# One pool of eight PSUM banks with named banks, and a new order of parts, in a two-layer attention and feed-forward kernel

## What was changed

The two rings go. One PSUM tensor spans all eight banks, and each word of the tensor list names its bank as `part/tile@bank`; a double-bank part takes that bank and the next. A part waits for the readers of whichever parts last had its banks. All five lists get a new order. The semaphores for the rows of maxima (`mrowsA`, `mrowsC`) become one for even and one for odd tiles. The fillers move: 88 become 71, of which 49 lie at parts of tiles 13 to 15, where 15 did. The input tiles X/2 to X/15 are loaded at the head of the sync list, and VectorE's statistics A0 of all tiles come ahead of its first A2.

```diff
-SMALL_RING, BIG_RING = 4, 2
+BANKS = 8
...
     "sync": """
-        K/0 A1/0 X/2 A1r/0 V/0 A1/1 X/3 A1r/1 S2/0 V/1 C0/0 A1/2 X/4 K/1 A3/0 Kr/1 C2.1/0 A3/1 C2r.1/0 A1r/2 A1/3
...
+        C0/0 C0/1 X/2 V/0 V/1 X/3 X/4 X/5 X/6 K/0 X/7 X/8 X/9 X/10 X/11 X/12 X/13 X/14 X/15 A1/0 A1r/0 A1/1 C0/2 C0/3
+        A1r/1 S2/0 K/1 A1/2 A3/0 Kr/1 A1/3 C2.1/0 A3/1 C2r.1/0 A1r/2 V/2 C2.1/1 C2r.1/1 A1r/3 K/2 V/3 A1/4 Kr/2 A3/2
...
     "tensor": """
-        A1/0 A1/1 S1.0/0 S1.1/0 A2.0/0 A2.1/0 A1/2 A2.2/0 A2.3/0 A2.0/1 A2.1/1 A2.2/1 A2.3/1 C2.1/0 A3/0 S2.0/0
-        S2.1/0 A4.0/0 A3/1 A1/3 A4.1/0 A4.2/0 A4.3/0 A5.0/0 A4.0/1 A5.1/0 A4.1/1 A6.0/0 A6.1/0 A4.2/1 A2.0/2 A1/4
...
-        B5.0/14 B5.1/14 D2/11 D4/10 C4.0/13 C4.1/13 B5.2/14 B1/15 C6.1/12 B6/14 C5/13 B2/15 B3/15 C1/14 B4/15 D3/11
-        B5.0/15 B5.1/15 C7/12 C6.0/13 D4/11 C6.1/13 C2.0/14 B5.2/15 C8/12 C2.1/14 B6/15 C9/12 C7/13 C10/12 C2.1/15
-        C8/13 C1/15 C9/13 C2.0/15 C10/13 D1/12 D2/12 C4.0/14 C4.1/14 D1/13 D2/13 C5/14 C4.0/15 C4.1/15 C6.0/14 D3/12
-        C6.1/14 C5/15 D4/12 D3/13 C7/14 C6.0/15 C6.1/15 C8/14 D4/13 C9/14 C10/14 C7/15 C8/15 C9/15 C10/15 D1/14
-        D2/14 D1/15 D2/15 D3/14 D4/14 D3/15 D4/15
+        A1/0@0 A1/1@0 C2.1/0@0 C2.1/1@1 S1.0/0@2 A2.0/0@4 A2.1/0@6 A2.2/0@0 A1/2@4 S1.1/0 A2.3/0@6 A2.0/1@0 A1/3@4
+        A3/0@5 A2.1/1@2 A2.2/1@6 A2.3/1@4 A4.0/0@0 A4.1/0@2 A4.2/0@6 A4.3/0@4 A3/1@2 A5.0/0@0 A5.1/0@1 A4.0/1@4
...
+        B5.1/15@2 C1/14@3 C10/11@6 C4.0/13@0 C4.1/13@2 C2.0/14@4 B5.2/15@5 C6.0/12@0 C6.1/12@6 D4/9@4 D3/10@5 B6/15@0
+        C5/13@1 C7/12@2 C2.1/14@3 D4/10@2 C8/12@0 D1/11@1 C6.0/13@6 C6.1/13@2 D2/11@4 C9/12@0 C1/15@1 C10/12@0
+        C2.0/15@1 C7/13@0 C2.1/15@2 C8/13@3 C4.0/14@0 C4.1/14@4 D1/12@2 C9/13@3 D3/11@6 D2/12@2 C10/13@7 D4/11@6
+        C5/14@0 C6.0/14@2 C4.0/15@4 C4.1/15@6 C6.1/14@0 D1/13@4 D3/12@5 D2/13@2 C5/15@4 D4/12@5 C7/14@4 C6.0/15@0
+        C6.1/15@2 C8/14@4 C9/14@5 D3/13@4 C10/14@5 C7/15@0 D4/13@1 C8/15@0 C9/15@1 C10/15@0 D1/14@1 D2/14@2 D1/15@0
+        D2/15@2 D3/14@0 D4/14@0 D3/15@0 D4/15@0
         """,
     "scalar": """
-        W.0/0 A0/0 A1/0 A0/1 S1.0/0 S1.1/0 A1/1 Kr/0 W.1/0 W.2/0 A0/2 A1/2 W.3/0 S2.0/0 S2.1/0 A3/0 A0/3 C2.1/0
...
+        W.5/0 W.2/0 A0/0 W.4/0 W.0/0 A1/0 W.3/0 W.1/0 Kr/0 A0/1 A0/2 A1/1 S1.0/0 C2.1/0 A0/3 C2.1/1 S1.1/0 A1/2 A0/4
...
     "vector": """
-        A0/0 K/0 A0/1 A0/2 S1.0/0 A2.0/0 SF.0/0 A2.1/0 A0/3 A2.2/0 A2.3/0 A2.0/1 A2.1/1 SF.1/0 A2.2/1 A2.3/1 A0/4
-        S2.0/0 SF.0/1 SF.1/1 A6.0/0 A6.1/0 B0/0 A2.0/2 A0/5 A2.1/2 A2.2/2 A2.3/2 A6.0/1 B2/0 A6.1/1 B3/0 B0/1 A2.0/3
...
+        A0/0 A0/1 K/0 A0/2 A0/3 A0/4 A0/5 A0/6 A0/7 A0/8 A0/9 A0/10 A0/11 A0/12 A0/13 A0/14 A0/15 A2.0/0 A2.1/0 A2.2/0
+        A2.3/0 S1.0/0 A2.0/1 A2.1/1 A2.2/1 A2.3/1 SF.0/0 SF.1/0 A6.0/0 A6.1/0 A2.0/2 B0/0 A2.1/2 A2.2/2 A2.3/2 A6.0/1
...
 FILL = """
-    A1/1:4 S1.0/0:3 A2.0/0:22 A2.2/0:3 A2.3/0:3 A2.0/1:6 A2.2/1:3 A2.3/1:3 S2.0/0:4 A4.0/0:3 A5.0/0:4 A4.0/1:6
-    A6.0/0:3 A2.0/2:3 A2.2/2:3 C9/15:3 D2/14:1 D1/15:2 D3/14:5 D4/14:4
+    A2.0/1:7 A4.0/0:9 A5.0/0:6 C6.0/14:10 C6.0/15:4 C9/14:4 D3/13:7 D1/15:12 D2/15:3 D3/14:9
     """


@@ -226,7 +235,7 @@
 def parsed(text):

     for word in text.split():
-        part, _, tile = word.partition("/")
+        part, _, tile = word.partition("@")[0].partition("/")
         yield part, int(tile)


@@ -234,19 +243,25 @@
 FILLERS = {(part, int(tile)): int(n) for part, tile, n in (word.replace(":", "/").split("/") for word in FILL.split())}


-def ring_uses(which, size):
-
-
-    at, order = {}, []
-    for tile, part in ((tile, part) for part, tile in PROGRAM["tensor"]):
-        if part in PARTS and PARTS[part][0] == which:
-            at[tile, part] = (len(order), order[-size] if len(order) >= size else None)
-            order.append((tile, part))
-    return at
+def bank_uses():
+
+
+    uses, owner, turns = {}, [None] * BANKS, [0] * BANKS
+    for word in PROGRAMS["tensor"].split():
+        name, at, bank = word.partition("@")
+        if at:
+            part, _, tile = name.partition("/")
+            key, b = (int(tile), part), int(bank)
+            span = range(b, b + 1 + PARTS[part][0])
+            uses[key] = (b, turns[b], list(dict.fromkeys(owner[i] for i in span if owner[i])))
+            turns[b] += 1
+            for i in span:
+                owner[i] = key
+    return uses


 def build(nc, a, out, TILES):
-    uses = [ring_uses(w, size) for w, size in enumerate((SMALL_RING, BIG_RING))]
+    uses = bank_uses()


     parts_kA = nc.dram_tensor("parts_kA", (TILES // KCHUNK, 2, KROWS, J0 * KCHUNK * P), BF16).ap()
@@ -262,10 +277,8 @@
             return ctx.enter_context(nc.semaphore(name))


-        big = [ctx.enter_context(nc.psum_tensor(f"big{i}", [P, 2 * BANK], F32)) for i in range(BIG_RING)]
-        small = [ctx.enter_context(nc.psum_tensor(f"small{i}", [P, BANK], F32)) for i in range(SMALL_RING)]
-        rings = (small, big)
-        full = [[sem(f"{name}{i}_full") for i in range(len(ring))] for name, ring in zip(("small", "big"), rings)]
+        psum = ctx.enter_context(nc.psum_tensor("banks", [P, BANKS * BANK], F32))
+        full = [sem(f"bank{i}_full") for i in range(BANKS)]


         ident = sb("ident", [P, P])
@@ -401,36 +414,34 @@
                 self.eng.wait_ge(S[f"{name}{t % 2}"], 16 * times * (t // 2 + 1))


+            def view(self, part):
+                bank = uses[self.tile, part][0]
+                return psum[:, bank * BANK:(bank + 1 + PARTS[part][0]) * BANK], full[bank]
+
+
             def fill(self):
-                which = PARTS[self.part][0]
-                use, prior = uses[which][self.tile, self.part]
-                if prior is not None:
-                    tile, p = prior
+                for tile, p in uses[self.tile, self.part][2]:
                     _, name, per_tile, k = PARTS[p]
                     self.eng.wait_ge(S[name], tile * per_tile + k)
-                b = use % len(rings[which])
+                ps, ready = self.view(self.part)
                 for _ in range(FILLERS.get((self.part, self.tile), 0)):
-                    nc.tensor.matmul(rings[which][b][:, 0:BANK], onesb[:], onesb[:].unsqueeze(1).broadcast_to([P, BANK // P, P]),
+                    nc.tensor.matmul(ps[:, 0:BANK], onesb[:], onesb[:].unsqueeze(1).broadcast_to([P, BANK // P, P]),
                                      start=True, stop=True)
-                return rings[which][b], full[which][b]
+                return ps, ready


             def read(self):
-                which = PARTS[self.part][0]
-                use, size = uses[which][self.tile, self.part][0], len(rings[which])
-                self.eng.wait_ge(full[which][use % size], use // size + 1)
-                return rings[which][use % size]
-
-
-            def seen(self):
-                which = PARTS[self.part][0]
-                return rings[which][uses[which][self.tile, self.part][0] % len(rings[which])]
+                bank, turn, _ = uses[self.tile, self.part]
+                self.eng.wait_ge(full[bank], turn + 1)
+                return self.view(self.part)[0]
+
+
+            def seen(self, part=None):
+                return self.view(part or self.part)[0]


             def go_on(self, part):
-                which = PARTS[part][0]
-                b = uses[which][self.tile, part][0] % len(rings[which])
-                return rings[which][b], full[which][b]
+                return self.view(part)

...
-                    sp.dma_start(QA[u][row:row + 2, :, :], mTA[u][c * H0:(c + 1) * H0, :]).then_inc(S["mrowsA"], 16)
+                    sp.dma_start(QA[u][row:row + 2, :, :], mTA[u][c * H0:(c + 1) * H0, :]).then_inc(S[f"mrowsA{u}"], 16)
...
-                    s.wait("mrowsA", t, 32)
+                    s.landed("mrowsA", t, 2)
```

More of the change, by code:

```diff
@@ new lines @@
+        V/7 C5/1 C0/4 C2.0/2 C2.1/2 C2r.0/2 C2.0/3 C2r.1/2 C2r.0/3 A3/6 C0/5 C2.1/3 C5/2 C2r.1/3 A1/8 A1r/8 A3/7 A1/9
+        V/8 C5/3 C2.0/4 D4/0 C0/6 C2r.0/4 C2.1/4 C2r.1/4 C0/7 C2.1/5 C5/4 D4/1 C2r.1/5 C2.0/5 C2r.0/5 A1/10 A1r/9 A3/8
+        C0/8 C2.1/6 C5/5 C2.0/6 C2r.1/6 V/9 C2r.0/6 A1/11 D4/2 A3/9 A1r/10 C0/9 C2.1/7 D4/3 C2r.1/7 V/10 A1/12 C5/6
+        A1r/11 A3/10 D4/4 V/11 C2.0/7 D4/5 C2r.0/7 C0/10 C2.1/8 A1/13 C2r.1/8 C5/7 A1r/12 A3/11 C2.0/8 C2r.0/8 V/12
+        C0/11 C2.1/9 A1r/13 C2r.1/9 C5/8 V/13 A1/14 C2.0/9 C2r.0/9 A1/15 A3/12 C0/12 D4/6 C2.1/10 C2r.1/10 C2.0/10
@@ L98 @@
+        C2r.0/10 A1r/14 D4/7 V/14 C5/9 A3/13 C5/10 C0/13 C2.1/11 C2r.1/11 C2.0/11 C2r.0/11 A3/14 D4/8 C0/14 C2.1/12
+        A1r/15 C2r.1/12 V/15 C5/11 C2.0/12 C2r.0/12 A3/15 C0/15 C2.1/13 C2r.1/13 C2.0/13 C2r.0/13 C5/12 C2.0/14 D4/9
+        C2r.0/14 C5/13 C2.1/14 D4/10 C2r.1/14 C2.0/15 C2.1/15 C2r.0/15 C2r.1/15 C5/14 D4/11 C5/15 D4/12 D4/13 D4/14
+        D4/15
         """,
     "tensor": """
-        A1/0 A1/1 S1.0/0 S1.1/0 A2.0/0 A2.1/0 A1/2 A2.2/0 A2.3/0 A2.0/1 A2.1/1 A2.2/1 A2.3/1 C2.1/0 A3/0 S2.0/0
@@ new lines @@
```

(91 more changed lines are left out.)

129 lines of the change are left out of this document (21 added, 108 removed), and 1 row of the table S.

## What the kernel has to compute

```python
x = x + _L0_xattn_ref(_layernorm(x), ctx_512, ctx_512)      # stage A: 32 query heads of 8, 8 key heads
x = x + _L0_ffn_ref(_layernorm(x), ...)                     # stage B: 8 experts of 128, the best 2 of them, and a shared one
x = x + _L1_xattn_ref(_layernorm(x), ctx_512, Wq, Wkv, Wout)# stage C: 16 heads of 16, causal
x = x + _L1_ffn_ref(_layernorm(x), w1, w2)                  # stage D: activations and weights quantised, hidden 1024
```

## The kernel as it stood

| | before |
|---|---|
| median of 3 runs | 594.73 us (594.09 to 596.68) |
| span of the profiled execution | 593.6 us |
| TensorE (PE) busy | 521.2 us, 88% |
| VectorE (DVE) busy | 376.4 us, 63% |
| ScalarE (ACT) busy | 362.5 us, 61% |
| GpSimd (POOL) busy | 280.4 us, 47% |
| mean granted TensorE clock | 0.975 |

### Profiler output for the unedited kernel

How to read it: one execution, slowest core, us unless ns; L and a number is a source line. 1 busy time by engine, 2 the same in 40 slices (tenths; PEclk the granted TensorE clock), 3 DMA queues, 4 the chain that set the end, 5 groups by cost and what they waited for, 6 DMA issues and landing times.

```text
span 593.6 us, 10888 instructions
## 1 busy us (share of the span) xinstructions
PE 521.2 (88%) x3891; PEld 326.8 (55%) x3904; DVE 376.4 (63%) x816; ACT 362.5 (61%) x707; POOL 280.4 (47%) x535
## 2 busy tenths in 40 slices
...
DMA packets 66446, 43.99 MB, mean 74 GB/s; under 512 B 36616, under 2 KB 61064, under 8 KB 66392
## 3 DMA queue, kind: packets, MB, share of 16 engines
...
HBM read 30.49 MB, written 12.39 MB: 72 GB/s over the span
## 4 chain that ended last, share of the span: by engine, by line
PE 59%; ACT 19%; DVE 14%; POOL 3%; issue 2%; DMA 2%; ACTq 0%; POOLq 0%; SPq 0%; DVEq 0%
PE big L650 19%; PE small L683 9%; ACT PA L878 6%; PE small L629 4%; DVE neg_maxA L1202 3%; PE small L748 2%; PE big L602 2%; PE small L796 2%; PE small L587 2%; PE big L719 2%; PE small L766 2%; PE big L413 2%; PE big L724 2%; DVE qscale L1189 1%; ACT z L954 1%
## 5 line engine op out<-in xcount | busy, mean ns | idle before, releaser
L1202 DVE TENSOR_REDUCE neg_maxA<-big 128x8 f32<-128x1024 f32 x64 | 76.7, 1216 | 23.6 <-PE big L602 23.1
L902 ACT ACTIVATE tB<-big,route_half 128x128 f32<-128x128 f32 x128 | 36.6, 370 | 73.3 <-PE big L650 73.3
L1106 POOL TENSOR_TENSOR vB<-vB,route_c 128x512 f32<-128x512 f32 x32 | 33.6, 1052 | 86.2 <-DVE vB L1261 85.8
L878 ACT ACTIVATE PA<-big 128x1024 f32<-128x1024 f32 x64 | 63.7, 1034 | 13.2 <-PE big L617 12.7
L650 PE MATMUL big<-w1T,xTB 128*128 128x512 f32 x128 | 64.5, 628 | 3.7 <-DVE vB L1254 3.7
L683 PE MATMUL small<-w2T,hTB 128*128 128x256 f32 x288 | 65.6, 382 | 1.0 <-ACT hTB L915 0.7
L650 PE MATMUL big<-w3T,xTB 128*128 128x512 f32 x128 | 60.3, 593 | 0.0
L683 PEld LDWEIGHTS small<-w2T,hTB 128*128 128x128 f32 x288 | 53.7, 190 | 9.4 <-issue 1.8
L1114 POOL TENSOR_SCALAR_AFFINE_SELECT PC<-PC 128x1024 f32<-128x1024 f32 x32 | 35.1, 1102 | 28.2 <-ACT PC L878 28.2
L1202 DVE TENSOR_REDUCE neg_maxC<-big 128x8 f32<-128x1024 f32 x32 | 38.4, 1213 | 15.0 <-PE big L724 14.9
L1222 DVE SCALAR_TENSOR_TENSOR tB<-tB,big 128x512 f32<-128x512 f32 (+1 forms) x48 | 26.2, 546 | 26.1 <-ACT tB L902 25.9
...
## 6 DMA issues: line engine op xcount, KB each, us to landing
...
```

Of the source, the lines that this page charges most:

```text
L878: return op(dst[:, 8 * j:8 * (j + 1), :], ps[:].rearrange("p (h t) -> p h t", t=P), ACT.Exp, scale=scale).then_inc(S[name], 1)
L902: ins = op(tB[:, (e0 + i) * HID:(e0 + i + 1) * HID], ps[:, i * HID:(i + 1) * HID], ACT.Tanh, scale=rt["half"][:, e0 + i:e0 + i + 1])
L1106: g.tensor_tensor(hB[:, sl].rearrange("p (e h) -> p e h", e=4), vB[:, sl].rearrange("p (e h) -> p e h", e=4), rt["c"][:, e0:e0 + 4].unsque ...
L1202: v.tensor_reduce(dst[:, 8 * j:8 * (j + 1)], ps[:].rearrange("p (h t) -> p h t", t=P), FREE, ALU.max, negate=True).then_inc(S[name], 1)
```

## A guess before measuring

The prediction took TensorE to bound the kernel and summed 594.7 - 10 (middle gaps) - 6 (start gain) + 5 (later start) + 2 (tail) = 586 us, with a range of 572 to 600 us.

## Measured

New time over old: 0.9643, so faster.

| | before | after |
|---|---|---|
| median | 594.41 us (593.27 to 596.68, 4 runs) | 574.29 us (570.23 to 576.69, 4 runs) |
| ratio | | 0.9643, 95% interval 0.9613 to 0.9673 |
| span of the profiled execution | 593.6 us | 568.4 us |
| PE busy | 521.2 us | 502.9 us |
| DVE, ACT, POOL busy | 376.4, 362.5, 280.4 us | 373.9, 362.2, 283.9 us |

The change made the kernel 3.6% faster, 20.1 us by the medians; 8.7 us were forecast. The profiled execution after is the fastest of its four. The other three ran at a mean clock of 0.981 to 0.984 and took 574.0 to 576.7 us, so about 4 us of the 25.2 us between the two profiles are the luck of one execution.

What follows compares the result with a forecast made beforehand.

Steps and rivals of the forecast that it cites:

- The gaps of TensorE between 150 and 450 us are 20.3 us, half can be had, 10 us: Middle of the kernel, 150 to 450 us: half of TensorE's 20.3 us of gaps taken as recoverable, 10 us less.
- A pool lets more double-bank parts be in flight, and that removes the waits: TensorE's short buffer waits: eight pooled banks allow three or four double-bank parts in flight, not two; counted within the 10 us.
- The start gives 6 us and costs 5: Head: score-buffer wait and 22 fillers go, 6 us less; inputs, statistics and large weights ahead of the queries, 5 us more.
- The tail costs 2 us net, the fillers may hold the clock: Tail: 49 fillers may hold the clock, worth about 3 us; the longer chain takes as much or more; 2 us net cost.
- The rival, a head 10 us late and a time of about 600 us: Head 10 us or more late, longer tail, a third of middle gaps recovered: about 600 us; slower had chance 0.18.

## Afterwards

### Why the direction was right and the size was wrong

The forecast was 8.7 us less, from 594.7 to 586 us. The kernel took 574.3 us in place of 594.4 us, 20.1 us less. The main cause of that is the new order of the parts together with the pool: the order gains only because any free bank may serve it. With the names of banks chosen by one rule (the bank free longest), the three cases beside the old kernel are:

| | four single banks and two pairs | one pool of eight |
|---|---|---|
| old order | 594.4 us (the kernel before) | 592.1 us, ratio 0.9918 |
| new order | 645.1 us, ratio 1.0788 | 571.8 us, ratio 0.9594 |

The pool alone gives 0.8% (interval 0.4% to 1.2%), the order alone costs 7.9%, and both together give 4.1% with these names and 3.6% with those of the change. So the new order takes off another 3.3% once the pool is there (0.9594 / 0.9918 = 0.967). The new fillers are part of that order: with the 49 of the tail left out of the changed kernel the ratio was 0.9732 in place of 0.9643, so about 0.9% hangs on them (the two intervals overlap slightly).

Where the order gains shows in the profiles of the two kernels with the pool. The stretch from the first to the last way back of stage B (B6, below "the middle") fell from 444.3 to 417.6 us. Of these 26.7 us, 12.5 are smaller gaps of TensorE (24.7 to 12.2) and 14.2 less busy time (419.7 to 405.5). Of the 14.2 us, 3.5 are the same 345 expert matmuls, recorded as 118.9 us in place of 122.4; the other 10.7 go with instructions that moved out of the stretch. The tail took back 4.1 us (60.8 to 64.9) and the head 0.7 us. The granted clock of the middle was 1.00 in both.

**"The gaps of TensorE between 150 and 450 us are 20.3 us, half can be had, 10 us": right in kind, too small, and this is the step that failed.** The whole term of the middle was 10 us, and the middle became 27.7 us shorter. In the 300 us that were looked at, the gaps fell from 20.3 to 9.4 us, 10.9 us, close to the term. But the whole stretch from the first to the last way back of stage B is 446 us long, and there they fell from 26.9 to 11.4 us, 15.5 us. The other 12.2 us are busy time: parts of stages C and D of the last tiles moved behind the stretch. The sum counted gaps in the middle and took the moved work as a cost of the tail, and never as a gain of the middle. The tail could take the work almost free, as it is a chain of latencies with TensorE idle in it (busy 36.6 of 60.3 us before): 91 more instructions that are no fillers, 3.1 us more time. Part of that cheapness is the fillers': without the 49 in the tail it took 6.9 us more than before.

**"A pool lets more double-bank parts be in flight, and that removes the waits": right for the waits for banks, wrong for the time.** The waits of TensorE in the middle can be sorted by the tensor that each row names: either the part's own input, or the reader of another part, which is a wait for a bank.

| | waits for a bank | waits for data |
|---|---|---|
| old order, two rings (the kernel before) | about 19 us | about 6 us |
| old order, one pool | about 11 us | about 13 us |
| new order, one pool (same rule of naming) | about 9 us | about 3 us |

So the pool took 8 us of waits for banks away, and 7 us of waits for data stood in their place (1.8 us for the normed input of stage C, 1.5 us for the hidden values of stage B, among others): the gaps fell only from 26.9 to 24.7 us. It was the new order that took the waits for data away. With the banks parted, the same new order had 50.4 us of gaps there, led by double-bank parts that waited for the readers of other parts' pairs.

**"The start gives 6 us and costs 5": right in its sum, wrong in its terms.** The first scores came 15.1 us later (36.2 against 21.1 us), not 5. The prediction charged the delay to the inputs, the statistics and the weights together; the rows name the weights. ScalarE spent 13.5 us on issuing the loads of three of them (3.10, 4.80 and 5.64 us, against 0.37, 0.60 and 0.53 us in the old kernel) and 2.5 us on the keys' loads before it could write the second normed tile, and TensorE waited 17.9 us for that tile. It waited 5.1 us more at the first product with the key and value weights of stage C, the last of the three loads; the profile names no releaser there. But the work behind lost little by it: the first A4 was 1.3 us later and the first B6 0.6 us earlier. That is the best case: in the kernel without the fillers of the tail, whose head is the same, the clock fell in the head and the first B6 came at 92.3 us, 4.4 us later than in the old kernel. The scores that began at 21.1 us in the old kernel had stopped again for 6.55 us, and its fillers, 21.5 us of TensorE's busy time in the head, had done no work. What counted in this head was when its last product came, not its first.

**"The tail costs 2 us net, the fillers may hold the clock": about right.** The tail took 3.1 us more, with more work in it. Without its 49 fillers it took 66.8 us at a granted clock of 0.85, with them 63.0 us at 0.96, so they are worth 3.8 us there.

**The clock elsewhere was left out.** In the profiled execution of the old kernel the mean granted clock was 0.975, in the four of the new one 0.981 to 0.993. In the old kernel it fell between 78 and 87 us, to 0.62:

```profile
78.00:87.00 9.00, 8.28 (x33) 4.74 (x32) 3.69 (x14) 4.44 (x8) 2.14 (x5) 0.62 0.14 38
```

TensorE was busy 8.28 of these 9 us, so about 3 us (8.28 x 0.38, an estimate) went here, after three us in which it had been busy for 1.27. This stretch lay in the trace of before and no term of the sum used it. It is a smaller part, and not a sure gain: the three executions of the new kernel at 0.981 to 0.984 must have had more of such time than the profiled one, though no trace of them was kept.

**The rival, a head 10 us late and a time of about 600 us, did half happen.** The scores were 15 us late, and the time did not follow, for the reason above.

What stays open: the profile divides the middle's gain into moved work and smaller gaps, but no run moved the one without the other, so it is not shown that the gaps would have closed without the move. Nor is it shown which of the five lists closes them, or what the head would take with the weight loads put back behind the first tiles. That the lists of the other engines held the old order back in the pool is read from its waits for data and was not tried by an edit.
